# A four-layer graph network on 50,000 nodes: when the edge lists, node lists and degrees are stored, and which queues load the weights

## The diff under test

The dist store becomes the first DMA of the slots phase, with a semaphore of its own on which ScalarE waits before it loads the distances; the other edge-list stores follow it there, on SyncE, while VectorE numbers. The stores of the slots phase (one word of each unit, node lists, degrees) move into the embedding, on SyncE behind the first 14 loads of x. The tiles that they read are allocated in scopes that last that long. The 39 weight loads are split by turns: 20 are issued by SyncE and 19 by ScalarE. No computation is changed.

```diff
--- before.py
+++ after.py
@@ -243,9 +243,13 @@
         self.tail_i = self.sb("tail_i", [NU, 1], I32)
         self.early = self.ctx.enter_context(ExitStack())
         self.dst = self.soon("dst", [P, KE + 1])
+        self.to_i = self.soon("to_i", [P, KE], I32)
+        self.node_i = self.soon("node_i", [P, KE], I32)
+        self.deg = self.soon("deg", [P, KE])
         self.slot = self.soon("slot", [P, KE])
         self.place = self.soon("place", [P, KE])
         self.place_i = self.soon("place_i", [P, KE + Q], I32)
+        self.lists = self.ctx.enter_context(ExitStack())
 
     def sb(self, name, shape, dt=F32):
         return self.ctx.enter_context(self.nc.sbuf_tensor(name, shape, dt))
@@ -253,6 +257,10 @@
     def soon(self, name, shape, dt=F32):
 
         return self.early.enter_context(self.nc.sbuf_tensor(name, shape, dt))
+
+    def held(self, name, shape, dt=F32):
+
+        return self.lists.enter_context(self.nc.sbuf_tensor(name, shape, dt))
 
     def indirect_sem(self, name):
 
@@ -341,7 +349,7 @@
             @block.sync
             def _(sp):
                 with nc.allow_non_contiguous_dma(reason="a bias as a column"):
-                    for dst, src in loads:
+                    for dst, src in loads[0::2]:
                         sp.dma_start(dst, src).then_inc(loaded, 16)
                 sp.wait_ge(loaded, 16 * len(loads))
 
@@ -362,6 +370,9 @@
 
             @block.scalar
             def _(act):
+                with nc.allow_non_contiguous_dma(reason="a bias as a column"):
+                    for dst, src in loads[1::2]:
+                        act.dma_start(dst, src).then_inc(loaded, 16)
                 act.wait_ge(root, 1)
                 nc.scalar.activation(sc[:, 2:3], sc[:, 1:2], ACT.Tanh).then_inc(tanh, 1)
 
@@ -585,23 +596,23 @@
 
 
     nc, ins = g.nc, g.ins
+    src_i = g.src_i = g.held("e_src", [P, KE], I32)
+    dist = g.dist = g.held("e_dist", [P, KE])
+    typ = g.typ = g.held("e_typf", [P, KE])
+    fac = g.fac = g.held("e_fac", [P, 2, ECHUNK, FACW])
+    zero = g.zero = g.held("e_zero", [1, 1])
     with ExitStack() as ctx:
         def sb(name, shape, dt=F32):
             return ctx.enter_context(nc.sbuf_tensor(name, shape, dt))
 
-        src_i = sb("e_src", [P, KE], I32)
         dst_i = sb("e_dst", [P, KE], I32)
         typ_i = sb("e_typ", [P, KE], I32)
         next_i = sb("e_nexti", [P, 1], I32)
-        dist = sb("e_dist", [P, KE])
         dst, same = g.dst, g.same
-        typ = sb("e_typf", [P, KE])
-        fac = sb("e_fac", [P, 2, ECHUNK, FACW])
         goes = sb("e_goes", [P, KE])
         dg = sb("e_dg", [P, P])
         firstb = sb("e_firstb", [P, P])
         tri = sb("e_tri", [P, P])
-        zero = sb("e_zero", [1, 1])
         pt = ctx.enter_context(nc.psum_tensor("e_pt", [P, 4, 512], F32))
         loaded = g.sem("e_loaded")
         pre = g.sem("e_pre")
@@ -610,7 +621,6 @@
         turned = g.sem("e_turned")
         ch = g.sem("e_chain")
         ready = g.sem("e_ready")
-        stored = g.sem("e_stored")
         flag = sb("e_flag", [1, 1], I32)
         disorder = sb("e_disorder", [P, 2])
         read = g.sem("e_read")
@@ -650,23 +660,6 @@
         sort_edges(g, flag, src_i, dst_i, typ_i, dist, next_i)
 
         with nc.Block() as block:
-            @block.sync
-            def _(sp):
-                sp.wait_ge(ready, 2)
-
-                sp.dma_start(g.src_idx.rearrange("c p k -> p c k"), src_i[:, :].rearrange("p (c k) -> p c k", k=KC)
-                             ).then_inc(stored, 16)
-                for n in range(2):
-                    sp.dma_start(g.edge_fac[:, :, n, :].rearrange("c p k -> p c k"), fac[:, n, :, :]).then_inc(stored, 16)
-
-
-                for place, values in ((g.lin[0, 0:NPAD], typ[:, :]), (g.lin[1, 1:NPAD + 1], same[:, :]),
-                                      (g.lin[2, 0:NPAD], g.lasts[:, :]), (g.lin[3, 0:NPAD], same[:, :]),
-                                      (g.dist_lin[0, :], dist[:, :])):
-                    sp.dma_start(place.rearrange("(p k) -> p k", p=P), values).then_inc(stored, 16)
-                sp.dma_start(g.lin[1:2, 0:1], zero[:, :]).then_inc(stored, 16)
-                sp.wait_ge(stored, 16 * (3 + 6))
-
             @block.gpsimd
             def _(pool):
 
@@ -753,15 +746,15 @@
         fix = sb("fix", [P, 1])
         tail = sb("tail", [P, 1])
         to = sb("to", [P, KE])
-        to_i = sb("to_i", [P, KE], I32)
+        to_i = g.to_i
         ends = sb("ends", [P, KE])
         goal = sb("goal", [P, 3, KE])
         load = sb("load", [P, 3, KE])
-        deg = sb("deg", [P, KE])
+        deg = g.deg
         cont = sb("cont", [P, KE])
         begins = sb("begins", [P, KE])
         begun = sb("begun", [P, P])
-        node_i = sb("node_i", [P, KE], I32)
+        node_i = g.node_i
         RW = NPAD // 14
         ra = [sb(f"ra{n}", [RADIAL, RW]) for n in range(2)]
         rloaded = [g.sem(f"k_rloaded{n}") for n in range(2)]
@@ -773,20 +766,22 @@
         asked = g.sem("k_asked")
         answered = g.sem("k_answered")
         ch = g.sem("k_chain")
-        filled = g.sem("k_filled")
+        timed = g.sem("k_timed")
         stored = g.sem("k_stored")
         LAST, FREE, BARE = range(3)
         with nc.Block() as block:
             @block.sync
             def _(sp):
-                sp.wait_ge(filled, 1)
-                with nc.allow_non_contiguous_dma(reason="one word of each unit"):
-                    sp.dma_start(g.tail_lin[:, :, 0].rearrange("c p -> p c"),
-                                 to_i[:, :].rearrange("p (c k) -> p c k", k=KC)[:, :, KC - 1]).then_inc(stored, 16)
-                for table, values in ((g.to_lin[:, 0], to_i[:, :]), (g.node_lin[:, 0], node_i[:, 0:KE]),
-                                      (g.deg_lin[0, :], deg[:, :])):
-                    sp.dma_start(table.rearrange("(p k) -> p k", p=P), values).then_inc(stored, 16)
-                sp.wait_ge(stored, 16 * 4)
+                sp.dma_start(g.dist_lin[0, :].rearrange("(p k) -> p k", p=P), g.dist[:, :]).then_inc(timed, 16)
+                sp.dma_start(g.src_idx.rearrange("c p k -> p c k"), g.src_i[:, :].rearrange("p (c k) -> p c k", k=KC)
+                             ).then_inc(stored, 16)
+                for n in range(2):
+                    sp.dma_start(g.edge_fac[:, :, n, :].rearrange("c p k -> p c k"), g.fac[:, n, :, :]).then_inc(stored, 16)
+                for place, values in ((g.lin[0, 0:NPAD], g.typ[:, :]), (g.lin[1, 1:NPAD + 1], g.same[:, :]),
+                                      (g.lin[2, 0:NPAD], g.lasts[:, :]), (g.lin[3, 0:NPAD], g.same[:, :])):
+                    sp.dma_start(place.rearrange("(p k) -> p k", p=P), values).then_inc(stored, 16)
+                sp.dma_start(g.lin[1:2, 0:1], g.zero[:, :]).then_inc(stored, 16)
+                sp.wait_ge(stored, 16 * (3 + 5))
 
             @block.gpsimd
             def _(pool):
@@ -808,6 +803,7 @@
             @block.scalar
             def _(act):
                 coeff = -0.5 / (CUTOFF / (RADIAL - 1)) ** 2
+                act.wait_ge(timed, 16)
                 for n in range(2):
                     act.dma_start(ra[n][:, :], g.dist_lin[:, n * RW:(n + 1) * RW].to_broadcast([RADIAL, RW])
                                   ).then_inc(rloaded[n], 16)
@@ -1065,7 +1061,6 @@
                 do(scan(deg[:, :], cont[:, :], begins[:, :], tail[:, 0:1], ALU.mult, ALU.add))
                 do(tt(deg[:, :], g.slot[:, :], deg[:, :], ALU.subtract))
                 do(stt(deg[:, :], deg[:, :], 1.0, g.lasts[:, :], ALU.add, ALU.mult))
-                v.sem_inc(filled, 1)
                 do(copy(g.first_row[:, :], to[:, 0:1]))
                 do(stt(fix[:, :], g.goes_on[:, :], float(SKIP), to[:, 0:1], ALU.mult, ALU.add))
                 do(copy(g.fix_row[:, :], fix[:, :]))
@@ -1094,6 +1089,7 @@
         xl = [g.sem(f"q_xl{j}") for j in range(CH)]
         put = [g.indirect_sem(f"q_put{j}") for j in range(CH)]
         stored = [g.sem(f"q_stored{j}") for j in range(CH)]
+        listed = g.sem("q_listed")
         turned = g.sem("q_turned")
         copied = g.sem("q_copied")
         product = g.sem("q_product")
@@ -1132,6 +1128,12 @@
 
                 for j in range(CH):
                     load(0, j)
+                with nc.allow_non_contiguous_dma(reason="one word of each unit"):
+                    sp.dma_start(g.tail_lin[:, :, 0].rearrange("c p -> p c"),
+                                 g.to_i[:, :].rearrange("p (c k) -> p c k", k=KC)[:, :, KC - 1]).then_inc(listed, 16)
+                for table, values in ((g.to_lin[:, 0], g.to_i[:, :]), (g.node_lin[:, 0], g.node_i[:, 0:KE]),
+                                      (g.deg_lin[0, :], g.deg[:, :])):
+                    sp.dma_start(table.rearrange("(p k) -> p k", p=P), values).then_inc(listed, 16)
                 for s in range(BATCHES + 1):
                     for j in range(CH + 3):
                         if s > 0 and j < CH:
@@ -1142,6 +1144,7 @@
```

(2 more changed lines are left out.)

## What the kernel has to compute

```python
def reference(x, src, dst, edge_attr_16, edge_type_8, edge_weight, ...):
    edge_index = jnp.stack([src, dst])
    x = _layernorm(x + _L0_gnn_ref(x, W, lin_bias, att, conv_bias, src, dst))       # hyperbolic attention, 4 heads
    x = _layernorm(x + _L1_gnn_ref(x, edge_index, W, att_src, att_dst, bias))       # attention, 1 head
    x = _layernorm(x + _L2_gnn_ref(x, edge_index, edge_type_8, ...))                # typed messages, GRU, twice
    x = _layernorm(x + _L3_gnn_ref(x, edge_index, edge_attr_16, edge_weight, ...))  # messages from distances
    return x

# _L0: h = proj(mobius_matvec(W, x)); h = proj(mobius_add(h, proj(expmap0(lin_bias))))
#      x' = logmap0(h); alpha = segment_softmax(leaky_relu(x'[dst].att_i + x'[src].att_j), dst)
#      out = proj(expmap0(relu(segment_sum(alpha * x'[src], dst) + conv_bias)))      (self loops added)
# _L2: for l in 0, 1: agg = segment_sum((h @ edge_W[l].T)[edge_type, src], dst); h = relu(gru_cell(agg, h))
# _L3: radial = exp(coeff * (distance - offsets)**2)                                 (50 offsets)
#      m = mlp([x[row], x[col], radial]); out = segment_sum(m, col); x = mlp([x, out])
```

## The kernel as it stood

| what | value |
|---|---|
| median of 3 runs | 6543.43 us (6539.59 to 6543.6) |
| profiled execution | 6534.31 us, span 6532.6 us |
| busy share of the span | PE 67%, DVE 78%, ACT 41%, POOL 54% |
| mean granted clock of TensorE | 0.84 of full speed |
| SyncE waits at the end of the edges phase, until the last list has landed | 5.4 us, after an issue that ended at 71.83 us |
| SyncE waits at the end of the slots phase, until the degrees have landed | 14.2 us, after an issue that ended at 397.51 us |
| issue of the nine edge-list stores by SyncE | 49.00 to 71.83 us |
| one weight load, issued by SyncE | 0.43 us of issue |

### Its profile

One profiled execution on the slowest core, in us unless ns is written; L12 is line 12 of the kernel. 1 busy time (PEld: TensorE's weight loads), 2 busy tenths in 40 slices (PEclk: granted clock), 3 DMA queues, 4 the chain that ended last, 5 costly groups with the idle time before them and its releaser, 6 DMA issues. The chain is left out here.

```text
span 6532.6 us, 64959 instructions
## 1 busy us (share of the span) xinstructions
PE 4369.1 (67%) x15481; PEld 2568.7 (39%) x15481; DVE 5100.4 (78%) x12778; ACT 2668.5 (41%) x5657; POOL 3531.1 (54%) x3057
## 2 busy tenths in 40 slices
PE   0123320333323444499999998999999996988886
PEld 0023310332322222255555554555555553544443
DVE  5768884999958999477777775899999994777775
ACT  2337751555535666222222222233333333444443
POOL 0007776777717665344444440666666644777776
PEclk9567765556565666699999999999999998999998
DMA  4227764767736776244444442444444434666663
GB/s 85 75 56 192 194 173 113 212 213 215 215 107 205 243 244 227 99 140 137 137 138 138 138 138 102 129 138 138 138 138 138 138 117 147 192 186 182 185 184 108
DMA packets 784850, 1011.16 MB, mean 155 GB/s; under 512 B 110593, under 2 KB 621252, under 8 KB 783130
## 3 DMA queue, kind: packets, MB, share of 16 engines
q1 hardware_dynamic: 552242, 567.62, 29.4%
q0 software_dynamic: 96208, 213.87, 11.5%
q10 hardware_dynamic: 136080, 226.42, 10.2%
HBM read 652.65 MB, written 354.98 MB: 154 GB/s over the span
## 5 line engine op out<-in xcount | busy, mean ns | idle before, releaser
L2469 PE MATMUL r_pm<-r_hm,r_w 128*128 128x448 f32 x3584 | 1369.1, 540 | 1.8 <-DVE r_at L2665 1.8
L2424 POOL DMA_INDIRECT r_r<-hr,r_idx x784 | 1017.4, 1298 | 305.1 <-issue 214.0
L2619 DVE SCALAR_TENSOR_TENSOR r_hm<-r_types,r_ht 128x896 f32<-128x896 f32 x896 | 1039.1, 1195 | 141.2 <-PE r_pm L2469 102.0
L2469 PEld LDWEIGHTS r_pm<-r_hm,r_w 128*128 128x128 f32 x3584 | 674.0, 191 | 629.2 <-issue 615.2
L1620 PE MATMUL y_pt<-ident,y_xn 128*128 128x128 f32 x784 | 181.7, 424 | 794.1 <-ACT y_xn L1657 794.1
L1154 POOL DMA_INDIRECT own0s<-q_r,place_i x392 | 393.9, 1005 | 550.7 <-DVEq L1380 439.6
L1566 POOL DMA_INDIRECT y_r<-own,y_idx x392 | 522.9, 1334 | 119.5 <-issue 119.5
L2820 POOL DMA_INDIRECT out<-f_xn,f_odx x392 | 411.8, 1050 | 127.5 <-issue 119.1
L1566 POOL DMA_INDIRECT y_r<-t,y_idx x392 | 412.8, 1053 | 119.4 <-issue 118.5
L1620 PEld LDWEIGHTS y_pt<-ident,y_xn 128*128 128x128 f32 x784 | 159.6, 226 | 807.6 <-ACT y_xn L1657 807.6
L2812 POOL DMA_INDIRECT f_r<-x,f_idx x392 | 391.3, 998 | 143.2 <-issue 118.2
(11 more groups left out here) (539 smaller groups left out, 10589.0 us busy)
## 6 DMA issues: line engine op xcount, KB each, us to landing
r_lines<-lin SPq DMA_DIRECT2D x112, 896.0 KB, 6.4
f_lines<-lin SPq DMA_DIRECT2D x56, 1344.0 KB
states<-y_r SPq DMA_DIRECT2D x56, 952.0 KB, 9.1
x<-y_xn ACTq DMA_DIRECT2D x56, 896.0 KB, 5.6
r_types<-lin SPq DMA_DIRECT2D x112, 448.0 KB, 4.0
y_se<-own0s SPq DMA_DIRECT2D x28, 959.0 KB, 7.4
own<-q_r SPq DMA_DIRECT2D x98, 266.0 KB, 5.2
t<-y_tr ACTq DMA_DIRECT2D x28, 924.0 KB, 4.0
```

Of the source, the lines that this page charges most:

```text
L2424: pool.indirect_dma_start(out=r[u % 4][:, q, :], out_offset=None, in_=g.hr[n], in_offset=bass.IndirectOffsetOnAxis(ap=idx[u % 4][:, q:q + ...
L2469: last = mm(pm[:, a, 0:HALF], w[:, k, :], hm[:, k, a * HALF:(a + 1) * HALF], start=(k == 0), stop=(k == TYPES - 1))
L2619: nc.vector.scalar_tensor_tensor(hm[:, k, :], types[u % 2][:, 0, :], float(k), ht[u % 2][:, :], ALU.is_equal, ALU.mult).then_inc(masked, 1)
```

## Timing with the edit

The kernel now needs 0.87% less time.

The kernel after takes 6484.93 us (median of four, 6482.12 to 6487.03) against 6541.51 us before (6539.02 to 6543.6): ratio 0.9913, 95% interval 0.9897 to 0.9928, 56.6 us less. The profiled execution took 6487.03 us, its span is 6485.3 us, the mean granted clock 0.839.

A forecast was written before the change was run, and what follows sets the result against it. The prediction took phase boundaries, SyncE's store waits and VectorE's wait for the last weight load, to bound the kernel where changed. Terms 26.3 + 16.3 + 8 = 50.6 us off 6543.4 us gave 6493 us, between 6479 and 6507 us.

The forecast's parts named there:

- What bounds it, and the direction: Where the change acts, phase boundaries bound: no engine computes during SyncE's store waits, VectorE awaits the last weight load; faster 0.94.
- The edge-list stores: End of the edges phase: of the 28.9 us gap before the next phase, 26.3 us go, about 2.5 us stay.
- The stores of lists and degrees: End of the slots (numbering) phase: of 18.3 us before the embedding's first load, 16.3 us go.
- The weight loads: Weights phase: two queues need half the issue, about 9.5 us, some lost to shared DMA engines: 8 us, bounds 0 to 9.5.
- That what is added hides: Numbering touches no DRAM; ScalarE's radial chain, 80 us ahead, covers 25 us delay; four stores fit SyncE's 38.9 us embedding wait.
- The sum: Whole kernel: 26.3 + 16.3 + 8 = 50.6 us off 6543.4 us, giving 6493 us.
- The rival: Moved stores delay the embedding's second load batch in chunks sharing the queue; later TensorE clock half a per cent lower: near 6560 us; slower 0.02.

## Review

### Why the change gained, and where the prediction was off

**The cause.** The kernel became 56.6 us faster (6541.5 to 6484.9 us, ratio 0.9913, 0.9897 to 0.9928) because three stretches became shorter in which VectorE had nothing to do and everything behind waited: the end of the edges phase, the end of the numbering phase (both held open by stores of which the next phase reads only one, the distances) and the weight loads ahead of VectorE's first instruction. Each part alone, against before at 6541.3 us on the same chip: edge-list stores in the numbering phase 32.1 us less; node-list and degree stores in the embedding 17.3 us less; weight loads on two queues 6.4 us less. Their sum of 55.8 us is what all three gave together there. From the first attention layer's start on, 5490.6 to 5494.8 us were left in every profile of these kernels, whichever part they had.

**What bounds it, and the direction: right.** The prediction said that phase boundaries bound the kernel here: SyncE waits for stores while VectorE has nothing to do. The gap between VectorE's last work in the edges phase and the next phase went from 28.9 to 2.7 us, the one behind the numbering from 18.3 to 1.9 us. Of the 28.9 us, though, only 5.4 were a wait for landing; for 20.8 us SyncE was still issuing.

**The edge-list stores, forecast 26.3 us: too small, and the term that missed.** Moved alone out of the end of the edges phase they gave 32.1 us. The term was read from one execution. In four profiles with these stores at the end of the edges phase that phase took 47.9, 49.5, 52.3 and 53.1 us up to the numbering, and the forecast rested on the shortest. Without them it takes 21.4 us, so they cost 26 to 32 us. The profiled execution was known to have taken 6534.3 us while the timed ones took 6539.6 to 6543.6; this was the sign that it held less than the usual wait. In the two profiles with these stores from the chip where the 32.1 us were measured (before took 6541.3 us there) the stretch was 52.3 and 53.1 us, 31 to 32 above 21.4. A chip where before took 6536.5 us showed 49.5 us, so the term varies with the chip, the execution or both.

**Which stores made that gap.** With only the three stores of short pieces moved (pieces of 14 and of 65 words, 10752 of 11522 packets), and the six long-row stores still waited for, the kernel already took 27.5 us less than before on its chip, and the numbering began 2.7 us later than with all nine moved. The six need 2.7 us of issue and were waited for 1.4 us. The short pieces cost most of their time in SyncE's issue. The first line is the first long-row store with nothing ahead of it, the others are the kernel before, where it stands behind the short pieces:

```profile
49.44 0.36 SPq L664 DMA_DIRECT2D lin<-e_typf  x1
```

```profile
49.44 10.53 SPq L660 DMA_DIRECT2D edge_fac<-e_fac  x2
60.02 9.11 SPq L666 DMA_DIRECT2D lin<-e_typf  x1
69.18 0.43 SPq L666 DMA_DIRECT2D lin<-same  x1
```

In a window of 36 us that holds all nine, DMA moved 85 GB/s in one profile. The Trainium skill, "DMA: Bandwidth & Descriptors", section "Specifications", asks for at least 512 B in a transfer for line rate, and its section "Why small descriptors are slow (HBM only)" gives a fixed cost per packet. The runs agree with both in direction: 10882 of the packets were under 512 B, and the gap went with them. How large the cost of one packet is was not measured.

**The stores of lists and degrees, forecast 16.3 us at the boundary: close, in part by luck.** Moved alone into the embedding they gave 17.3 us (ratio 0.9973, 0.9963 to 0.9984). From the numbering's start to the embedding's it was 333.3 to 335.7 us with the stores, and 317.0 to 318.8 without. On the chip of the 17.3 us the stretch fell from 335.7 to 317.0 us, 2.4 us more than forecast, and the embedding became about 1 us longer, for which nothing was charged.

**The weight loads, forecast 8 us within 0 to 9.5: a little too large.** It was 6.34 us in the profile of the whole change, and the loads on two queues alone gave 6.4 us. The issue did halve: the last load was issued by 10.3 us instead of 18.9, 8.6 us earlier, and most loads took SyncE 0.43 us and ScalarE 0.45 us. But the wait behind the last issue grew from 4.0 to 6.3 us. The DMA view of the two weights phases shows a part of why; each digit is the busy share of the DMA engines, in tenths, in a fortieth of the window, which is 23 us long for before and 17 us for after:

```profile
DMA  0003414323169996534634541242141332221320
```

```profile
DMA  0000283664949899999999978634122113132100
```

Before, the DMA engines were full (9) in only three slices and mostly stood at 1 to 6; after, they are nearly full from about 5 to 10 us. So the transfers no longer keep pace with the issue. But from about 11 us on the engines stand at 1 to 4 again, and the last load lands only at 16.5 us; what these last microseconds wait for was not found. The Trainium skill, "DMA: Bandwidth & Descriptors", section "Issuing engines are not separate DMA queues", says that issuing on several engines saves only the sequencer's time, and that this is usually small beside the DMA itself. The first half agrees with the trace: 8.6 us of issue saved, 6.3 of them kept. The second half doesn't hold for these 39 loads of at most 192 KB: issued by SyncE alone they took 18.1 of the 22.9 us before VectorE's first instruction.

**That what is added hides: nearly right.** ScalarE's chain that makes the radial table lost 10 us of its lead over VectorE and kept 71. SyncE's idle wait in the embedding shrank from 38.9 to 29.3 us. The forecast charged nothing for either. The embedding took 626.7 to 627.1 us in the three profiles with the four stores in it and 625.3 to 626.3 us in the five without: about 1 us, whose place in the phase was not found.

**The sum.** 50.6 us were forecast and 56.6 measured. With the parts as timed alone, plus 5.8 on the edge stores, plus 1.0 on the lists and minus 1.6 on the weights make 55.8, what all three together gave beside them. The time of 6484.9 us lies in the range of 6479 to 6507 us, nearer its lower end. The rival, stores that hold back the embedding and a lower clock later on, did not come: the embedding grew by about 1 us, and the mean granted clock was 0.840 before and 0.839 after. Its 6560 us were also not added up: half a per cent of the 5494 us behind the embedding is 27 us, an estimate, and the rest of the 67 us was given no price.

**What stays open.** Why the same packets take 20% more time in some profiles than in others was not found. The long ones and the 49.5 us are from different chips, but no kernel with these stores is known to have been profiled on both, so chip and execution are not told apart. Which of the four list stores holds the numbering phase open was not tried either.

### What to carry to other kernels

Look for phase ends where one engine issues and waits for stores that the next phase doesn't read (one that it does read goes first, with a semaphore of its own), and move those stores beside work that leaves the issuing engine's queue idle: here a numbering phase whose long chain on VectorE touches no DRAM, and an embedding in which SyncE had an idle wait of 38.9 us. What goes is issue and landing together, and the price is that their tiles must live longer. Read such a wait from several executions when the profiled one is shorter than the timed ones: a phase that ended in a burst of thousands of short pieces was 1.6 to 5.2 us longer in other profiles, and all of it was on the path. If only some stores can be moved, move the ones of short pieces.

### What was not expected of the hardware

- The same store traffic, 11522 packets of 3.07 MB from SyncE's queue, took 91.1% to 109.7% of 16 engines' time in a window of 36 us, in kernels with identical stores, on at least two chips; the phase that waits for it took 47.9 to 53.1 us.
- An issue can be held up by the packets ahead of it. In the kernel after, SyncE's issue of one store of long rows behind the short-piece stores lasted 16.70 us, and the ones behind it 0.43 and 0.84 us:

```profile
48.10 19.85 SPq L779 DMA_DIRECT2D edge_fac<-e_fac  x2
67.99 16.70 SPq L782 DMA_DIRECT2D lin<-e_typf  x1
84.73 0.43 SPq L782 DMA_DIRECT2D lin<-same  x1
85.21 0.84 SPq L782 DMA_DIRECT2D lin<-lasts  x1
```

  Before it was 9.11 us for the same store, and 0.36 us in the kernel where it stands ahead of all short pieces. That the radial table's loads and stores on ScalarE's queue, which run at the same time now, made 9.11 into 16.70 was not tested.
- SyncE and ScalarE issued loads side by side at 0.43 and 0.45 us each; SyncE alone took 0.43 us.
